# A loop over three attention blocks written out on five engines of a graph network kernel

### Which function is being tuned?

```python
x = _layernorm(x + L0(x))                  # segment sum over edges, 512->1024->512 MLP
cond = silu(emb(noise) @ f_w1 + f_b1) @ f_w2 + f_b2
x1 = x
for i in range(4):                         # NUM_BLOCKS
    y = cond_layer_norm(x, cond, s1_w[i], s1_b[i], b1_w[i], b1_b[i])
    q, k, v = y @ wq[i] + bq[i], y @ wk[i] + bk[i], y @ wv[i] + bv[i]      # 4 heads of 128
    scores = einsum('ehd,ehd->eh', q[src] * 128**-0.5, k[dst])
    attn = segment_softmax(scores, src)
    x = x + segment_sum(attn * v[dst], src) @ wo[i] + bo[i]
    y = cond_layer_norm(x, cond, s2_w[i], s2_b[i], b2_w[i], b2_b[i])
    x = x + relu(y @ m_w1[i] + m_b1[i]) @ m_w2[i] + m_b2[i]
x = _layernorm(x1 + x)
```

### What does the change do?

On each of the five engines the device loop `Fori(0, L - 1)` becomes a Python loop, so the three turns are emitted one after the other. `now` is called without the engine, so the values in waits and the block numbers in addresses are constants and no longer registers. The order of the work on each engine stays as it is.

```diff
-            with sp.Fori(0, L - 1) as i:
-                block_loads(now(i, sp), True)
+            for i in range(L - 1):
+                block_loads(now(i), True)
             block_loads(last, False)
...
-            with pool.Fori(0, L - 1) as i:
-                pool_block(now(i, pool), True)
+            for i in range(L - 1):
+                pool_block(now(i), True)
             pool_block(last, False)
...
-            with act.Fori(0, L - 1) as i:
-                c = now(i, act)
+            for i in range(L - 1):
+                c = now(i)
                 attention(c)
                 products(wo_m1, c, 2 * i + 1)
                 products(m2_qkv, c, 2 * i + 2)
...
-            with dve.Fori(0, L - 1) as i:
-                c = now(i, dve)
+            for i in range(L - 1):
+                c = now(i)
                 attention(c)
...
-            with pe.Fori(0, L - 1) as i:
-                c = now(i, pe)
+            for i in range(L - 1):
+                c = now(i)
                 attention(c)
```

### Where does the old version spend its time?

The page is one execution under the profiler, slowest core; times in us unless marked ns, Lnnn a source line. Parts: engine busy times, 40 slices in busy tenths (PEclk is TensorE's granted clock), DMA queues, the critical chain, the costliest instruction groups (busy, mean ns, idle before and its releaser), DMA issues.

```text
span 1804.9 us, 34510 instructions
## 1 busy us (share of the span) xinstructions
PE 1753.3 (97%) x11706; PEld 1498.9 (83%) x11706; DVE 1234.1 (68%) x2182; ACT 771.4 (43%) x1270; POOL 559.1 (31%) x878
## 2 busy tenths in 40 slices
PE   6999999999999999999999999999999999999998
PEld 6997554688999788879998888799987888999877
DVE  5998546636787767357776683577767845778675
ACT  4553220124666342236664412366644213666531
POOL 1000722402333634023335440123346401233383
PEclk9999999999999999999999999999999999999999
DMA  4002200221121312211112131211121132111221
GB/s 126 1 1 103 99 29 36 102 81 44 45 60 31 91 58 81 80 45 31 60 46 82 41 105 44 74 40 48 60 79 44 37 111 73 40 44 60 61 94 69
DMA packets 62825, 110.80 MB, mean 61 GB/s; under 512 B 14680, under 2 KB 24920, under 8 KB 62656
## 3 DMA queue, kind: packets, MB, share of 16 engines
q1 hardware_dynamic: 62656, 108.64, 18.8%
HBM read 86.62 MB, written 22.00 MB: 60 GB/s over the span
## 4 chain that ended last, share of the span: by engine, by line
PE 88%; DVE 4%; issue 3%; POOL 1%; DVEq 1%; DMA 1%; ACT 1%; SPq 0%; POOLq 0%; ACTq 0%
PE ps L1420 51%; PE ps L1453 14%; PE ps L1537 6%; PE ps L1486 4%; PE ps L1410 4%; PE ps L1353 3%; PE ps L1379 2%; PE ps L1479 2%; PE ps L1492 2%; DVE masked_s L1129 1%; DVE hot L979 1%; DMA x<-in_x_dram 1%; DMA rep<-rec_dram 1%; POOL kh L676 0%; DVE hot L982 0%
## 5 line engine op out<-in xcount | busy, mean ns | idle before, releaser
L1113 DVE TENSOR_TENSOR pT<-ps,pT 128x640 fp32r<-128x640 f32 (+1 forms) x320 | 243.9, 804 | 153.0 <-ACT pT L894 153.0
L1420 PE MATMUL ps<-kh,q_parts 128*128 128x512 f32 (+3 forms) x1440 | 319.3, 366 | 13.7 <-DVE small L1129 9.6
L1420 PE MATMUL ps<-yT,w 128*128 128x512 f32 (+1 forms) x1728 | 330.1, 352 | 0.0
L1420 PEld LDWEIGHTS ps<-yT,w 128*128 128x128 f32 x1728 | 280.6, 189 | 45.0
L894 ACT CAST pT<-ps 128x640 fp32r<-128x640 f32 (+1 forms) x320 | 202.3, 684 | 258.9 <-PE ps L1537 246.4
L1420 PEld LDWEIGHTS ps<-kh,q_parts 128*128 128x128 f32 (+1 forms) x1440 | 245.9, 187 | 63.0 <-DVE small L1129 11.2
L1420 PE MATMUL ps<-w,kh 128*128 128x512 f32 (+1 forms) x960 | 236.7, 397 | 7.5 <-POOL kh L676 6.4
L834 ACT ACTIVATE s<-masked_s,small 128x1280 f32 (+1 forms) x156 | 215.0, 1378 | 1.9 <-DVE small L1132 1.9
L1453 PE MATMUL ps<-pT,v 128*128 128x256 f32 (+1 forms) x1600 | 214.3, 280 | 0.0
L1420 PEld LDWEIGHTS ps<-w,kh 128*128 128x128 f32 (+1 forms) x960 | 175.0, 187 | 47.1 <-POOL kh L676 6.6
L1453 PEld LDWEIGHTS ps<-pT,v 128*128 128x128 f32 x1600 | 199.5, 190 | 0.0
(11 more groups left out here) (171 smaller groups left out, 2439.0 us busy)
## 6 DMA issues: line engine op xcount, KB each, us to landing
mask<-mask_dram SPq DMA_DIRECT2D x24, 640.0 KB, 5.1
x_spill<-x SPq DMA_DIRECT2D x36, 256.0 KB
x<-x_spill SPq DMA_DIRECT2D x36, 256.0 KB, 4.7
rep<-rec_dram SPq DMA_DIRECT2D x64, 128.0 KB, 3.2
w_raw<-in_L_gnn_m_w_dram SPq DMA_DIRECT2D x8, 1024.0 KB, 5.6
mask_y<-mask_dram SPq DMA_DIRECT2D x12, 640.0 KB, 5.2
mask_dram<-mask_out SPq DMA_DIRECT2D x10, 640.0 KB, 2.9
w_l<-in_L_gnn_W_dram SPq DMA_DIRECT2D x2, 2048.0 KB, 10.1
```

What stands on the lines that cost most here:

```text
L1113: nc.vector.tensor_tensor(pT[:, 1, places, k * P:k * P + R], turn_bank(half, R), pT[:, 0, places, k * P:k * P + R].bitcast(F32), ALU.subtr ...
L1420: mine = mm(to, left(a), right(b), start=first and n == 0, stop=final and n == 2)
```

### How fast was the old version?

| what | value |
|---|---|
| median of 3 runs | 1804.51 us (1804.0 to 1805.22) |
| profiled execution, its own time | 1806.64 us |
| span of its profile | 1804.9 us |
| TensorE matmul busy | 1753.3 us (97%) |
| TensorE weight load busy | 1498.9 us (83%) |
| VectorE busy | 1234.1 us (68%) |
| ScalarE busy | 771.4 us (43%) |
| GpSimd busy | 559.1 us (31%) |
| chain that ended last: TensorE / VectorE / issue | 88% / 4% / 3% |
| mean granted TensorE clock | 0.993 of full speed |

### What was expected?

The prediction took TensorE, busy for 97% of the span, to bound the kernel. Removing two jumps back, 4.48 + 4.44 = 8.9 us, gave 1804.5 - 8.9 = 1795.6 us, with a range of 1793.5 to 1799.

### Did it help?

New time over old: 0.9973, so close to no change.

The changed kernel takes 1800.66 us (median of 11 runs, 1797.6 to 1802.42) where the kernel before, run beside it, takes 1804.51 (1800.77 to 1806.28). The ratio is 0.9973, with an interval of 0.9966 to 0.9981, which is 3.4 to 6.1 us faster. The forecast was 8.9 us, to 1795.6. The profiled execution has a span of 1800.5 us (1802.24 us of its own time, the second longest of the eleven), 4.4 us less than the one before. The profiled execution of the kernel before took 1806.64 us, more than any of the eleven runs beside it (at most 1806.28), so neither trace shows a typical run.

The account below looks back on a forecast made before the run.

Parts of the forecast that it names:

- the loop costs time at its jumps back: At the loop's jumps back, VectorE, about to mask the second unit, waits for nothing visible, 3.72 and 3.69 us.
- registers in waits cost nothing on the path, and straight code neither: First attention, with register waits, takes 178.87 us; written-out fourth 178.94, so neither registers nor fetching copied code should cost anything.
- each jump is worth 4.48 and 4.44 us, 8.9 us together: Second and third attentions, behind jumps back, exceed the first by 4.48 and 4.44 us; removing both jumps saves 8.9 us.
- the saved time stays saved: All 8.9 us lie on the path; the product stretches between attentions, bound by TensorE, can't take the gain back.
- new holes where straight code is fetched (22 us): Six added stage starts each cost a fetch hole of about 3.7 us, giving about 1818 us; chance of slower 0.03.

### Why was the prediction half right?

The main cause of the gain is VectorE's jump back at the end of the loop. The first instruction at the head of the loop comes some 4.7 us after the branch, and until then VectorE can't mask the scores that all else waits for; 2.3 us of that end up in the time of each of the two jumps. With VectorE alone left in a loop the kernel took 1805.16 us, as much as before (ratio 0.9999, 0.9990 to 1.0008); with VectorE alone straight it took 1798.99 us (ratio 0.9964, 0.9950 to 0.9978), a gain no smaller, as far as the intervals tell, than that of the full change (ratio 0.9973, 0.9966 to 0.9981).

**That the loop costs time at its jumps back: right.** The hole, 3.72 us of "issue" in the chain of waits, was gone in the changed kernel, where 1.64 us of "issue" were left, as ahead of the written-out fourth attention of the kernel before. The Trainium skill, page "Runtime: NRT & Kernel Launch", section "Instruction fetch mechanics", says of this that "Branching breaks sequential prefetch", so that a taken branch to a page not held waits for its fetch. The trace agrees as far as it goes: the two taken branches on VectorE are followed by the hole, and the end of the third turn at some 1526.9 us, where the branch falls through, is not. With VectorE's loop alone put back, one instruction queue moved 62 packets instead of 50. How much of the 4.7 us the fetch takes, no run here shows.

**That registers in waits cost nothing on the path, and straight code neither: right for the attentions.** With TensorE's pauses at the end of each attention filled by 15 transposes of the identity ("filled" below), attentions of straight code took 178.86 to 178.88 us each, and the first attention of the loop kernel with the same filling, with its waits on registers, 178.91. The stretches of products between attentions were 0.1 to 0.2 us longer wherever VectorE ran a loop (185.79 to 185.96 us against 185.66 to 185.72). In the profiled pair that was 0.3 us over the three of them, which I had not counted.

**That each jump is worth 4.48 and 4.44 us, 8.9 us together: wrong, and this is the step that failed.** I took the whole difference between attentions behind a jump (183.35 and 183.31 us) and those without one (178.87 and 178.94) for the jump, and put the part of it that was clock to "behind that hole". The 0.98 I read is the mean over a whole attention and doesn't say where the clock fell; in the third attention a part of it fell at the far end. I also read the 3.72 us of "issue" as nearly the whole price, though 1.64 of them stand in straight code too. The two differences were nearly equal by chance. Their parts, as an estimate priced by the loop kernel with the filling, in which one jump had no dip behind it:

| part | second attention | third attention |
|---|---|---|
| hole of the jump (181.17 - 178.87) | 2.30 | 2.30 |
| dip of the clock behind the jump | 2.18 (8 us window at 0.57) | 0.96 (4 us window at 0.57) |
| dip at the end of the attention, no jump near it | none | 1.18 |
| sum | 4.48 | 4.44 |

The 181.17 and the 182.13 us are attentions of the filled loop kernel, behind a jump with the full clock and behind one with a dip of some 3 us. The 0.96 is their difference; 2.18 and 1.18 are what then remains of 183.35 and 183.31. So of the 8.9 us, 4.6 were the holes, 3.1 the clock behind them in that one execution, and 1.2 a dip that no loop had caused.

**That the saved time stays saved: wrong in the profiled pair.** The kernel before had one dip at the end of an attention, the changed kernel two, which made its second attention 180.24 us and its fourth 181.38 instead of 178.87: 3.9 us, 2.7 more than the 1.2 before. So 7.7 us went with the jumps, 2.7 came back, and the four attentions together were 5.0 us shorter; the span was 4.4 us shorter, as the products gained 0.3 and the stretches ahead of the first and behind the last attention lost 0.8. I had taken the ends of attentions to be as steady as the first and the fourth looked in one trace. They aren't: the kernel with only VectorE looped had a first and a fourth attention of 180.5 us, and the one with only VectorE straight 180.3. The eleven runs of the changed kernel fit this: their spans go from 1795.9 to 1796.6 us at a mean clock of 0.996, over 1797.6 to 1799.5 at 0.994 and 0.995, to 1800.5 and 1800.7 at 0.993. The 8.9 us were moreover read from an execution of 1806.64 us, longer than any of the eleven beside it, and taken off their median of 1804.51.

The account closes in the pair with the filling, where the profiled executions are also the median runs: 1794.93 us straight against 1801.22 looped, 6.3 us. That is 4.6 us of holes, 0.96 of clock behind one jump, 0.4 in the three stretches of products and 0.2 ahead of the first attention; 0.1 is left. Unfilled, the change gave 3.4 to 6.1 us. Whether straight code has more dips at the ends of attentions than looped code, or as many, the intervals leave open.

**The rival of the prediction, new holes where straight code is fetched (22 us): wrong.** No attention and no stretch of products of the changed kernel shows one, and its instruction queues moved 1.84 MB against 2.17 MB before.

### What carries over to other kernels?

Ask of a jump back not how long it takes but which engine it takes out of the chain: VectorE's cost 2.3 us of the path each time and ScalarE's, nearly as long, at most 0.5. When two stretches of one trace are compared and their clock columns differ, take the clock out first: price the stretch at the full clock, and count on dips to come and go between runs, wherever TensorE pauses. Pauses of 1 us at a fixed place can be worth about as much as the jump one is after: 15 idle transposes put into them at the end of each attention gave 0.22% in the looped kernel (0.12 to 0.31%), where the whole change gave 0.27% (0.19 to 0.34%).

### What did the runs show of the hardware?

A pause of TensorE of 0.99 us and one of 0.88, with 1.03 us of work between them, were followed in two attentions of the changed kernel by some 3 to 7 us with the granted clock at its lower level (1.2 GHz), and in its other two by none. Such a dip at the end of an attention cost 1.2 to 2.5 us. With the pauses cut to 0.42 us at most there was no dip in any of the eight attention ends in the profiles of the two kernels with filled pauses. The Trainium skill, page "TensorE: Matmul & The Clock Gate", section "What's actually happening", says that the window in which the activity of TensorE is judged is free-running and does not begin anew with a kernel. That would make the same pause fall well or badly from run to run; the traces agree in that the dips come behind some and not behind others of the same pauses, and change place from kernel to kernel, but no run here moved a pause against the window.

Not only VectorE's jump is slow: ScalarE's branch, with VectorE's loop written out, was followed by 4.32 us without an instruction, against some 4.7 for VectorE.
